# Reordering the 16 x 16 base inverse on VectorE, and the first inverse eviction on ScalarE, in a gated linear attention kernel

### What does this kernel compute?

```python
mixed = jax.nn.silu(jnp.sum(windows * conv_w[None, None], axis=2))   # x @ w_qkv, 4 taps
def step(state, inp):
    q_t, k_t, v_t, g_t, b_t = inp
    state = state * jnp.exp(g_t)[:, :, None, None]
    kv_mem = jnp.einsum('bhd,bhde->bhe', k_t, state)
    delta = (v_t - kv_mem) * b_t[:, :, None]
    state = state + jnp.einsum('bhd,bhe->bhde', k_t, delta)
    out_t = jnp.einsum('bhd,bhde->bhe', q_t, state)
    return (state, out_t)
...
core = norm_w * (core * rms_inv) * jax.nn.silu(z_heads)
return core.reshape(Bx, Tx, VALUE_DIM) @ w_out
```

### What was edited?

VectorE: the base inverse's transposes ("turns") stay ahead of the product eviction of place a, and the four operations that pair and mask ("pairs") go behind it. Columns 7 to 10 go behind the eviction of place b. Columns 11 and 12 of half 1 move from the start of slot 17 to slot 16, ahead of two taps of a convolution; columns 13 and 14 and the identity stay at the start of slot 17. ScalarE: in slots 13 and 17 the eviction of the inverse's first product (`off`) goes ahead of z's Silu and of the table load behind it. No operation is added or left out.

```diff
@@ scalar
+                for a in range(2):
+                    n = unit_at_only(slot, INVERSE + 4 * a)
+                    if n is not None:
+                        H = 2 * n + a
+                        e.wait_ge(on["inv_pe"], 6 * H + 1)
+                        e.activation(off[:, :, 0:32], tile_ps, ACT.Copy, scale=c["neg_odd"][:, 0:1]).then_inc(on["inv_act"], 1)
                 if n_z is not None:
                     e.wait_ge(on[f"z_load{a_z}"], 16 * (n_z + 1))
                     z_half = z[:, :, a_z * BANK:(a_z + 1) * BANK]
...
                 for a in range(2):
-                    n = unit_at_only(slot, INVERSE + 4 * a)
-                    if n is not None:
-                        H = 2 * n + a
-                        e.wait_ge(on["inv_pe"], 6 * H + 1)
-                        e.activation(off[:, :, 0:32], tile_ps, ACT.Copy, scale=c["neg_odd"][:, 0:1]).then_inc(on["inv_act"], 1)
                     n = unit_at_only(slot, INVERSE + 4 * a + 1)
@@ base_inverse
-                if section == 0:
+                if section == "turns":
...
+                if section == "pairs":
                     e.wait_ge(on["base"], step + 4)
...
-                    if section == (1 if j < 4 else 2 if j < 7 else 3 if j < 11 else 4):
+                    if section == (1 if j < 4 else 2 if j < 7 else 3 if j < 11 else 4 if j < 13 else 5):
...
-                if section == 4:
+                if section == 5:
@@ vector, the loop over slots
                 n = unit_at_only(slot, 17)
                 if n is not None:
-                    base_inverse(n, 1, 4)
+                    base_inverse(n, 1, 5)
...
-                    for section, at in ((0, 10 + 4 * a), (1, 11 + 4 * a), (4, 12)):
+                    for section, at in (("turns", 10 + 4 * a), (1, 11 + 4 * a)):
                         n = unit_at_only(slot, at)
-                        if n is not None and (section < 4 or a == 0):
+                        if n is not None:
                             base_inverse(n, a, section)
+                n = unit_at_only(slot, 12)
+                if n is not None:
+                    base_inverse(n, 0, 4)
+                    base_inverse(n, 0, 5)
                 read_at(slot, "a")
+                for a in range(2):
+                    n = unit_at_only(slot, 10 + 4 * a)
+                    if n is not None:
+                        base_inverse(n, a, "pairs")
                 gate_out(slot)
                 subtract(slot, 1)
+                n = unit_at_only(slot, 16)
+                if n is not None:
+                    base_inverse(n, 1, 4)
                 convolve(slot, (2, 1))
                 for a in range(2):
                     n = unit_at_only(slot, 11 + 4 * a)
                     if n is not None:
                         base_inverse(n, a, 2)
+
+                read_at(slot, "b")
+                for a in range(2):
+                    n = unit_at_only(slot, 11 + 4 * a)
+                    if n is not None:
                         base_inverse(n, a, 3)
-
-                read_at(slot, "b")
```

### What did one profiled run look like?

One profiled execution on the slowest core, in us unless ns is written; L12 is line 12 of the kernel. 1 busy time (PEld: TensorE's weight loads), 2 busy tenths in 40 slices (PEclk: granted clock), 3 DMA queues, 4 the chain that ended last, 5 costly groups with the idle time before them and its releaser, 6 DMA issues. The chain is left out here.

```text
span 4202.3 us, 83038 instructions
## 1 busy us (share of the span) xinstructions
PE 3981.7 (95%) x29437; PEld 2279.5 (54%) x29437; DVE 3248.8 (77%) x8334; ACT 2588.5 (62%) x6087; POOL 1042.0 (25%) x1110
## 2 busy tenths in 40 slices
PE   7999999999999999999999999997899999999999
PEld 4455555555555555555555555555444444444444
DVE  4787888788788878888878887876446989898940
ACT  3566666666666666666666666665445656574643
POOL 1233333343333343343333333432100000000000
PEclk9999999999999999999999999999999999999999
DMA  3233334333434433333333343333403545455510
GB/s 129 82 74 84 82 86 87 81 83 84 90 75 87 119 81 84 89 79 82 86 84 82 85 89 82 81 79 83 98 1 118 164 148 169 148 174 153 183 58 10
DMA packets 290733, 402.99 MB, mean 96 GB/s; under 512 B 25774, under 2 KB 125362, under 8 KB 290258
## 3 DMA queue, kind: packets, MB, share of 16 engines
q1 hardware_dynamic: 253458, 330.57, 25.6%
q0 software_dynamic: 36864, 67.13, 12.3%
HBM read 288.56 MB, written 113.25 MB: 96 GB/s over the span
## 5 line engine op out<-in xcount | busy, mean ns | idle before, releaser
L676 PE MATMUL bank<-x_blocks,rows_b 128*128 128x512 f32 x1536 | 712.9, 597 | 0.9 <-ACT partial L914 0.9
L1327 DVE SCALAR_TENSOR_TENSOR conv<-raw,conv_w,conv 128x1024 f32<-128x1024 f32 x384 | 537.6, 1400 | 81.8 <-ACT conv L1008 76.7
L676 PE MATMUL bank<-x_blocks,w_pair 128*128 128x512 f32 x1152 | 553.5, 608 | 28.6 <-DVE z_extra L1279 13.6
L831 PE MATMUL bank<-w_out_unit,oT 128*128 128x512 f32 x1008 | 489.8, 608 | 1.8 <-ACT out_stage L931 0.9
L676 PEld LDWEIGHTS bank<-x_blocks,rows_b 128*128 128x128 f32 x1536 | 274.4, 190 | 249.5 <-issue 231.7
L676 PEld LDWEIGHTS bank<-x_blocks,w_pair 128*128 128x128 f32 x1152 | 204.7, 191 | 225.6 <-issue 163.2
L1664 PE MATMUL bank<-xnT_f,w_gu 128*128 128x512 f32 x704 | 324.6, 605 | 1.2 <-ACT xnT_f L2163 0.9
L1683 PE MATMUL bank<-w_down,hidden 128*128 128x512 f32 x704 | 316.8, 593 | 1.7 <-DVE x_blocks L1742 1.7
L2233 ACT ACTIVATE step_decay<-dt,rate 128x512 f32<-128x512 f32 x256 | 183.4, 720 | 218.6 <-DVE h L2342 216.5
L1673 PE MATMUL bank<-xnT_f,w_gu 128*128 128x512 f32 x704 | 316.8, 593 | 0.5 <-DVE hidden L1704 0.5
L1129 ACT ACTIVATE k_scaled<-o 128x128 f32<-128x128 f32 x512 | 154.2, 303 | 211.0 <-DVE o L1427 194.2
(11 more groups left out here) (270 smaller groups left out, 8396.1 us busy)
## 6 DMA issues: line engine op xcount, KB each, us to landing
x_after<-out_stage POOLq DMA_DIRECT2D x256, 256.0 KB, 4.1
rows_b<-bc_rows SPq DMA_DIRECT2D x256, 256.0 KB, 3.6
rows_c<-bc_rows SPq DMA_DIRECT2D x256, 256.0 KB, 3.7
w_pair<-in_w_qkv SPq DMA_DIRECT2D x128, 256.0 KB, 4.2
decay<-gc_rows SPq DMA_DIRECT2D x64, 512.0 KB, 4.9
z<-z_rows SPq DMA_DIRECT2D x64, 512.0 KB, 4.6
z_rows<-x_blocks SPq DMA_DIRECT2D x96, 256.0 KB, 5.2
w_pair<-in_w_z SPq DMA_DIRECT2D x64, 256.0 KB, 3.3
```

What stands on the lines that cost most here:

```text
L676: made = e.matmul(bank[:, :], weight[:, j, :], part(0, m)[:, j, :], start=j == 0 and m in (1, 5), stop=j == 1, skip_group_check=True)
L831: made = e.matmul(out_rows(N, t)[:, :], turned_to(N, t)[:, r, :], w_out[:, N % 2, r, :], start=r == 0, stop=r == REP - 1)
L1327: e.scalar_tensor_tensor(acc, raw[:, i, tap:tap + T], conv_w[:, tap, col:col + 1], acc, ALU.mult, ALU.add).then_inc(on["conv"], 1)
```

### How fast was the old version?

| | |
|---|---|
| time, median of 3 runs | 4206.58 us (4205.53 to 4207.33) |
| profiled execution | 4204.1 us, span 4202.3 us |
| busy share of the span | TensorE 95%, VectorE 77%, ScalarE 62%, GpSimd 25% |
| 1500 to 2000 us, TensorE busy | 480.56 us of 500, granted clock 1.00 |
| 1500 to 2000 us, VectorE, ScalarE, GpSimd busy | 404.47, 335.03, 177.41 us of 500 |

### Faster or slower?

Change in run time: -2.4%.

The changed kernel takes 4104.3 us against 4206.95, a ratio of 0.9756 with a 95% interval of 0.9739 to 0.9773: 102.6 us, or 3.2 us for each of the 32 units. The forecast was 4132 us with a lower end of 4108.

What follows compares the result with a forecast made beforehand. TensorE was taken to bound the attention; 1.28 + 0.99 + 0.5 = 2.8 us a unit, 89 us over 32 units, less 14 us for surfacing waits, gave 75 us: 4132 us, range 4108 to 4168.

Steps and rivals of the forecast that it cites:

- allowance for new waits: Whole kernel: 14 us, an estimate, taken off the summed gain for waits that surface once the listed ones are gone.
- first inverse eviction: Slot 13, ScalarE: put ahead of z's Silu and a table load, it lands before TensorE asks; 0.99 us a unit won.
- mask of half 1: Slot 17: with columns 11 and 12 moved to slot 16 it comes about 1.75 us earlier; 1.28 us a unit won.
- second level's eviction: ScalarE's convolution starts earlier with the pairs behind VectorE's product eviction; 0.5 of TensorE's 0.65 us wait a unit won.
- z's eviction: TensorE's 0.46 us wait: it comes earlier, but the next product hangs on an unmoved VectorE output addition; nothing counted.
- The four waits: TensorE's waits of 1.28, 0.99, 0.65 and 0.46 us, each about once a unit; at most 3.4 us a unit to win.
- The way to a slower kernel: Slot 16 lacks room for 1.75 us, delaying state copy and TensorE; 15 us lost, 4222 us; chance of slower 0.03.

### Why was the prediction wrong: three gaps closed whole, and the allowance for new waits was not needed?

The kernel was forecast at 4132 us, 75 less than the kernel before, with 4108 as the lower end; it took 4104.3. The main cause: TensorE sets the pace of the attention, and about once a unit it had stood still for each of four evictions or operands. Three of these gaps closed in full when the operation that TensorE wanted went ahead of others in the queue of VectorE or ScalarE. The slot with the first inverse eviction of half 0 became shorter by 1.05 us, the slot with the mask of half 1 by 1.36 us, the slot with the second level's eviction by 0.71 us, and the two slots around z's eviction by 0.11 us: 3.23 us a unit, which makes 103 us over 32 units, against 102.6 us measured. TensorE's busy time in the stretch from 1500 to 2000 us rose from 480.56 to 497.52 us of 500.

Point by point:

- *TensorE is the limit and its waits are the gain to be had.* Right. The four waits were 3.4 us a unit, and 3.2 came back.
- *TensorE's wait of 1.28 us for GpSimd's mask of half 1 would go, since columns 11 and 12 leave the start of the slot and cost little in the one before.* Right. The mask began 3.44 us behind the start of slot 17 instead of 5.19, earlier by the whole 1.75 us between the two pairs of columns. With only these columns put back the kernel took 4149.0 us, 44 us more than the changed one, with the mask's wait of 1.3 us back in each unit. Slot 16 had room: VectorE had waited there about 1 us for ScalarE, and the scan's state copy still ended 0.85 us before TensorE wanted it. The way to a slower kernel that the prediction named, the two columns delaying that copy and TensorE behind it, did not occur.
- *The wait of 0.99 us for the first inverse eviction would go, with the eviction ahead of z's Silu and table load on ScalarE.* Right, but the account of it was too simple: the prediction tied it to slot 13 alone. In slot 17 the same eviction stood behind Silu and table load as well, and the wait for the mask hid it. Done alone in the kernel before, the reordering of ScalarE gave 32 us (4175.7 us); undone in the changed kernel it cost 60 us (4167.2 us), and TensorE then waited for it twice a unit. Columns 11 and 12 moved alone in the kernel before gave only 20 us (4190.1 us) where they are worth 44 in the changed kernel, as a second wait for that eviction took the mask's place. The sum for these two parts came out right because both were in the change; the prediction had not seen that one needs the other, and in this it was lucky.
- *The second level's eviction would give 0.5 of its 0.65 us, with the pairs behind VectorE's product eviction.* Too small: the slot became shorter by 0.71 us. With only the pairs put back ahead of the product's eviction the kernel took 4125.6 us, 21 us more, and the wait returned whole.
- *z's eviction would give nothing, as the next step hangs on an output addition that does not move.* Right in kind. The wait of 0.46 us became one of 0.3 us for ScalarE's out_stage eviction. In the unit shown the output addition began 11.01 us behind the start of its slot before and 10.89 after, and z's slots became shorter by about as much, 0.11 us. With only columns 7 to 10 put back the kernel took 4107.4 us, which the intervals don't separate from the changed kernel, and z's slots were 0.12 us longer again.
- *14 us were taken off the sum for waits that surface once these are gone.* This is the step that failed. From 500 to 2600 us the only new wait was the one of 0.3 us that belongs to z's slots, which the sum had already set to nothing. The allowance rested on no row. At the three places whose waits went, the operand was now there first: in slot 17 the mask had ended at 1567.21 us and TensorE asked for it at 1567.67; the first eviction had ended at 1528.99 and was asked for at 1530.45 in slot 13, and at 1570.53 and 1572.02 in slot 17; in slot 18 the second level's had ended at 1582.51 and was asked for at 1583.31.

From the forecast of 75 us to 102.6, with all 32 units taken to be like the one shown: 14 us of allowance, 7 us of the second level (0.21 us x 32), 4 us from two gaps that were a little longer than the waits listed in them (1.05 for 0.99 and 1.36 for 1.28: 0.14 us x 32), and 4 us from z's slots, which the sum had at nothing (0.11 us x 32), make 29 us, against the 28 missed.

### What carries over to other kernels?

When one engine paces a kernel, list its waits by period and ask for each what stands ahead of the awaited operation in its own engine's queue; an operation with no early reader, like a Silu and its table load, belongs behind one that the pacing engine waits for. Before adding gains up, look behind each wait for the next one that it hides: a part can be worth 32 us alone and 60 us undone. Allow for waits that surface only where a row shows how little slack the next operand has.

### What did the runs show of the hardware that had not been expected?

A small VectorE addition of two operands in SBUF took 0.70 us where its neighbours took 0.17 or 0.18; a GpSimd operation in SBUF had begun 0.05 us ahead of it. From the timeline of the changed kernel, both engines:

```profile
1546.17 0.18 DVE L1192 TENSOR_TENSOR rows_b<-rows_b 128x24 f32<-128x24 f32 x1
1546.33 0.72 POOL L1478 TENSOR_TENSOR rows_b<-w_pair 128x256 f32<-128x256 f32 x1 [1.32 <-PE bank L676]
1546.38 0.70 DVE L1194 TENSOR_TENSOR n_base<-n_base,rows_b 128x24 f32<-128x24 f32 x1
```

The VectorE addition ends at 1547.08 us, 0.03 us behind GpSimd's end at 1547.05. The same addition in the other half of the unit, at 1589.10 us with no GpSimd operation beside it, took 0.18 us. The Trainium skill, page "SBUF — State Buffer", section "SBUF: two separate sides", says that VectorE and GpSimd share a port pair as an exclusive lock, and that of a VectorE operation with two operands in SBUF and a GpSimd operation that reads SBUF the later one is blocked; the trace agrees for this pair of operations. The change met this by chance: the first multiply of the pairs has a mean of 523 ns before and 289 ns after, from 500 to 2600 us (one row of before and one of after; behind the first bar busy us and mean ns, behind the second idle us):

```profile
L1172 DVE TENSOR_TENSOR rows_b<-l_quads,strict_even 128x128 f32<-128x128 f32 x47 | 24.6, 523 | 1.6
```

```profile
L1174 DVE TENSOR_TENSOR rows_b<-l_quads,strict_even 128x128 f32<-128x128 f32 x49 | 14.2, 289 | 0.9
```

In one half of the unit shown it took 0.79 us before, beginning 0.09 us behind a GpSimd operation of 0.72 us, and 0.28 us after, when the product's eviction of 0.69 us had gone ahead and taken up that stretch. That eviction, which adds a product in PSUM to an operand in SBUF, was not stretched. What share this has in the 0.71 us by which that slot became shorter is not shown.
